# Two attention stages on one core: both score pairs of a step together, and weighted sums whole instead of in halves

## The diff under test

The scores of both pairs of the next step are issued one behind the other, and the small matmuls of the diagonal block follow for both pairs after that. Half of the pieces follow, then the whole weighted sum of the step over all its columns at once, then the other half of the pieces. The waits for free PSUM places, for exponentials and for the copied sum keep their values.

```diff
@@ -760,51 +760,49 @@
                 return pe.matmul(to, HALVES[head_rows(e, HALF_ROWS), f, :], block[head_rows(e, HALF_ROWS), f, :],
                                  start=False, stop=f == 1)
 
-            def scores(t, pair):
+            def scores(t):
+
                 u, s = divmod(t, ns)
                 qc, kb, lo = a.steps[s]
                 g = u % G
-                if s == 0 and pair == 0:
+                if s == 0:
                     pe.wait_ge(a.maxed[g], (u // G + 1) * 64)
                 diagonal = kb * P - qc * CH
                 has = 0 <= diagonal < CH
-                n = 2 * t + pair
-                banks = score_banks(n)
-                if n >= SCORE_PAIRS:
-                    pe.wait_ge(a.exp_done, n - SCORE_PAIRS + 1)
-                for e in range(2):
-                    rows = head_rows(e, R_ALL)
-                    mm = pe.matmul(banks[:, e, lo:CH], KA[rows, g, pair, kb * P:(kb + 1) * P],
-                                   QA[rows, g, pair, qc * CH + lo:(qc + 1) * CH], start=True, stop=not has)
+                for pair in range(2):
+                    n = 2 * t + pair
+                    if n >= SCORE_PAIRS:
+                        pe.wait_ge(a.exp_done, n - SCORE_PAIRS + 1)
+                    for e in range(2):
+                        rows = head_rows(e, R_ALL)
+                        mm = pe.matmul(score_banks(n)[:, e, lo:CH], KA[rows, g, pair, kb * P:(kb + 1) * P],
+                                       QA[rows, g, pair, qc * CH + lo:(qc + 1) * CH], start=True, stop=not has)
+                    if not has:
+                        mm.then_inc(a.score_full, 1)
                 if has:
-                    block = DIST[:, g, pair, :, :] if a.layer == 0 else MASK[:, 0, :, :]
-                    for f in range(2):
-                        for e in range(2):
-                            mm = diagonal_half(banks[:, e, diagonal:diagonal + P], block, e, f)
-                mm.then_inc(a.score_full, 1)
-
-            def weighted(t, part):
-
-
+                    for pair in range(2):
+                        banks = score_banks(2 * t + pair)
+                        block = DIST[:, g, pair, :, :] if a.layer == 0 else MASK[:, 0, :, :]
+                        for f in range(2):
+                            for e in range(2):
+                                mm = diagonal_half(banks[:, e, diagonal:diagonal + P], block, e, f)
+                        mm.then_inc(a.score_full, 1)
+
+            def weighted(t):
                 u, s = divmod(t, ns)
                 qc, kb, lo = a.steps[s]
                 b, g = divmod(u, G)
-                if kb == 0 and part == 1:
-                    return
-                cols = slice(lo, CH) if kb == 0 else (slice(lo, (lo + CH) // 2), slice((lo + CH) // 2, CH))[part]
-                if part == 0 and kb == 0 and 2 * u + qc > 0:
+                if kb == 0 and 2 * u + qc > 0:
                     pe.wait_ge(a.ot_free, 2 * u + qc)
-                if part == 0:
-                    pe.wait_ge(a.exp_done, 2 * t + 2)
+                pe.wait_ge(a.exp_done, 2 * t + 2)
                 last = s + 1 == ns or a.steps[s + 1][0] != qc
                 for h in range(HG):
                     e, pair = divmod(h, 2)
-                    mm = pe.matmul(PS[32 * h:32 * h + VW, OT_BANK, cols],
+                    mm = pe.matmul(PS[32 * h:32 * h + VW, OT_BANK, lo:CH],
                                    V[:, b, kb, (g * HG + h) * VW:(g * HG + h + 1) * VW],
-                                   PR[:, t % 2, 2 * pair + e, cols],
-                                   start=(kb == 0), stop=last and part == 1)
-                if kb == 0 or part == 1:
-                    mm.then_inc(a.pv_done, 1)
+                                   PR[:, t % 2, 2 * pair + e, lo:CH],
+                                   start=(kb == 0), stop=last)
+                mm.then_inc(a.pv_done, 1)
 
             def side(k, item):
                 kind, u, i = item
@@ -839,21 +837,17 @@
             if a.layer == 0:
                 pe.wait_ge(fold_copied, 1)
             total = a.units * ns
-            for pair in range(2):
-                scores(0, pair)
+            scores(0)
             for t in range(total):
                 todo = a.side[t]
                 cut = (len(todo) + 1) // 2
                 if t + 1 < total:
-                    scores(t + 1, 0)
+                    scores(t + 1)
                 for x in todo[:cut]:
                     side(*x)
-                weighted(t, 0)
-                if t + 1 < total:
-                    scores(t + 1, 1)
+                weighted(t)
                 for x in todo[cut:]:
                     side(*x)
-                weighted(t, 1)
             for x in a.side[total]:
                 side(*x)
```

## What the kernel has to compute

```python
x = x + attn_a(layernorm(x))   # full attention with an ALiBi bias
x = x + ffn(layernorm(x))
x = x + attn_b(layernorm(x))   # causal attention with rotary positions
x = x + ffn(layernorm(x))

# either attention, at its core
scores = q @ k.T * scale       # + alibi bias, or -inf above the diagonal
out = softmax(scores) @ v
```

## Baseline

| | us |
|---|---|
| runs, median (lowest to highest) | 1844.09 (1828.53 to 1859.64) |
| profiled execution, its own time | 1830.23 |
| profiled execution, its span | 1828.2 |
| TensorE matmul busy | 1617.5 (88%) |
| TensorE weight load busy | 819.3 (45%) |
| VectorE busy | 1238.0 (68%) |
| ScalarE busy | 964.0 (53%) |
| GpSimd busy | 248.0 (14%) |

### Its profile

One profiled execution on the slowest core, in us unless ns is written; L12 is line 12 of the kernel. 1 busy time (PEld: TensorE's weight loads), 2 busy tenths in 40 slices (PEclk: granted clock), 3 DMA queues, 4 the chain that ended last, 5 costly groups with the idle time before them and its releaser, 6 DMA issues.

```text
span 1828.2 us, 37358 instructions
## 1 busy us (share of the span) xinstructions
PE 1617.5 (88%) x15868; PEld 819.3 (45%) x15868; DVE 1238.0 (68%) x2573; ACT 964.0 (53%) x1136; POOL 248.0 (14%) x282
## 2 busy tenths in 40 slices
PE   3558799999999999999987984679999999999888
PEld 2334344444444444444434552345555555554356
DVE  3328588888888888888804763557777777777033
ACT  1300466666667666666782330045655556556543
POOL 2319982000000000000002441000000000000021
PEclk8655799999999999999998996589999999999889
DMA  8522120000000000000000112101001001000000
GB/s 161 211 101 87 55 106 37 26 24 23 23 23 23 23 23 23 25 26 1 2 2 1 70 73 98 56 9 40 35 32 41 31 35 40 28 26 2 2 18 29
DMA packets 32309, 77.42 MB, mean 42 GB/s; under 512 B 4768, under 2 KB 16304, under 8 KB 27616
## 3 DMA queue, kind: packets, MB, share of 16 engines
q1 hardware_dynamic: 29360, 65.08, 10.4%
q0 software_dynamic: 2784, 9.96, 1.6%
HBM read 55.10 MB, written 20.01 MB: 41 GB/s over the span
## 4 chain that ended last, share of the span: by engine, by line
PE 70%; DVE 11%; SPq 7%; DMA 4%; ACT 4%; issue 3%; POOL 1%; DVEq 0%; ACTq 0%; POOLq 0%
PE PS L802 24%; PE PS L777 17%; PE PS L820 13%; PE PS L760 7%; DVE MX L909 5%; PE PS L324 3%; DMA QA<-MT 2%; ACT WORK L871 2%; PE PS L834 2%; DVE WORK L591 2%; DMA ks<-SPL 1%; SPq L949 1%; SPq L1056 1%; ACT OT L885 1%; SPq L676 1%
## 5 line engine op out<-in xcount | busy, mean ns | idle before, releaser
L909 DVE TENSOR_REDUCE MX<-PS 128x1 f32<-128x512 f32 (+3 forms) x1792 | 1040.1, 628 | 314.9 <-PE PS L760 221.7
L871 ACT ACTIVATE WORK<-PS 128x1024 f32<-128x1024 f32 (+3 forms) x896 | 827.4, 933 | 509.9 <-PE PS L760 368.2
L820 PE MATMUL PS<-KA,QA 50*128 50x512 f32 (+3 forms) x1792 | 519.2, 453 | 34.3 <-SPq L968 22.1
L802 PE MATMUL PS<-WORK,V 128*9 128x256 f32 (+4 forms) x6656 | 506.4, 376 | 13.9 <-ACT OT L885 9.0
L777 PE MATMUL PS<-QA,KA 50*128 50x512 f32 (+3 forms) x1792 | 433.4, 475 | 43.2 <-DMA QA<-MT 40.7
L777 PEld LDWEIGHTS PS<-QA,KA 50*128 50x128 f32 x1792 | 171.7, 185 | 392.6 <-issue 198.4
L820 PEld LDWEIGHTS PS<-KA,QA 50*128 50x128 f32 x1792 | 267.0, 195 | 91.2 <-DVE MX L909 63.4
L760 PE MATMUL PS<-MASK,HALVES 64*128 64x128 bf16 x2048 | 193.7, 227 | 0.0
L802 PEld LDWEIGHTS PS<-WORK,V 128*9 128x9 f32 x6656 | 98.8, 88 | 162.7 <-issue 74.9
L760 PE MATMUL PS<-DIST,HALVES 64*128 64x128 bf16 x2048 | 169.4, 228 | 0.0
L517 POOL TENSOR_TENSOR RS<-VE,HALF 128x4 f32<-128x4 f32 x32 | 32.5, 1015 | 748.0 <-DVE VE L584 748.0
(11 more groups left out here) (73 smaller groups left out, 723.6 us busy)
## 6 DMA issues: line engine op xcount, KB each, us to landing
QA<-qs SPq DMA_DIRECT2D x128, 128.0 KB
KA<-ks SPq DMA_DIRECT2D x64, 256.0 KB
qs<-SPL SPq DMA_DIRECT2D x16, 512.0 KB, 2.7
ks<-SPL SPq DMA_DIRECT2D x16, 512.0 KB, 2.8
WORK<-in_up_w POOLq DMA_DIRECT2D x9, 512.0 KB, 8.9
WORK<-in_down_w POOLq DMA_DIRECT2D x9, 512.0 KB, 4.0
X<-in_x SPq DMA_DIRECT2D x4, 512.0 KB, 6.6
QA<-MT SPq DMA_DIRECT2D x128, 8.0 KB, 1.8
```

Source lines behind the costliest of these rows:

```text
L802: mm = pe.matmul(PS[32 * h:32 * h + VW, OT_BANK, cols], V[:, b, kb, (g * HG + h) * VW:(g * HG + h + 1) * VW], PR[:, t % 2, 2 * pair + e, c ...
L820: mm = pe.matmul(bank_[:, 0:width], QA[rows, g, pair, qt * P:(qt + 1) * P], KA[rows, g, pair, half * CH:half * CH + width], start=True, st ...
L871: nc.scalar.activation(PR[:, t % 2, 2 * pair:2 * pair + 2, lo:CH], score_banks(n)[:, :, lo:CH], ACT.Exp).then_inc(a.exp_done, 1)
L909: nc.vector.tensor_reduce(to, bank_[:, 0:width], AX_X, ALU.max).then_inc(a.side_free, 1)
```

## On the chip

The edit saved 1.9% of the run time.

| | us |
|---|---|
| the kernel of the change, median of 11 runs (lowest to highest) | 1798.8 (1795.68 to 1803.68) |
| the kernel before beside it, median of 10 runs (lowest to highest) | 1837.19 (1828.19 to 1860.28) |
| ratio of undisturbed runs, 95% interval | 0.981 [0.9782, 0.9837] |
| profiled execution of the change, its own time and its span | 1807.43 and 1805.4 |

The change made the kernel 1.9% faster, about 35 us; with an interval from 1.6 to 2.2%, whether the gain is over 2% stays open. The profiled execution stands some 9 us above the median: in its window from 200 to 270 us the granted clock was 0.89, against 0.95 in the trace of before, and one early unit took 55.9 us where the later ones take 47.7.

The account below looks back on a forecast made before the run. TensorE was taken to set the pace in both attentions until another engine paces a step. 50 + 12 - 15 = 47 us, about 52 with ScalarE idle time won back, took 1,829 to 1,777 us, range 1,738 to 1,815.

Parts of the forecast that it names:

- a gain of over 2%: Whole kernel: the case faster by over 2% got 0.64, within 2% 0.27, slower 0.09.
- A weighted sum's start saved per step: Both attentions, TensorE: one whole sum instead of two halves saves 0.13 us on 384 steps not on the first key block, 50 us.
- The 12 us for one switch fewer from pieces to a sum: Both attentions, TensorE: maxima run into a weighted sum once per step, not twice; estimated a quarter of 0.13 us, 12 us.
- The 5 us for the running sum's copy: ScalarE: some idle time after the running sum's copy won back, raising the gain from 47 to about 52 us.
- Putting both diagonals behind both scores saves no TensorE work: Scores and diagonal blocks of both pairs: the new order was claimed to save TensorE nothing, so no term was added.
- VectorE takes back 15 us: First attention, 112 plain steps: four maxima take VectorE 2.58 us, so about 0.03 of 0.16 us is kept; some 15 us lost.
- room for VectorE on diagonal steps and in the causal attention: Diagonal steps and causal attention: VectorE has room, so no loss was deducted from the saving there.
- The rival, scores waiting for exponentials: Second pair's scores wait for the previous step's second exponential: 0.2 us on 448 steps, 90 us, near 1,868 us; slower 0.09.

## Review

### Why the prediction had the direction right and the gain too high

**What set the outcome.** TensorE makes score pieces of 128x512 for the next unit (a batch and four heads), VectorE takes their row maxima, and three PSUM places pass between them. TensorE's savings became time only in part, because its next piece, and with it the weighted sum, has to wait for a place: the wait for full maxima takes back about 46 us of 77. With each maximum taken over every second column, in the kernel of the change and in the one before, the change shortened a unit from 46.66 to 43.96 us in the first attention and from 32.78 to 30.69 in the causal one, 77 us over 16 units each. With full maxima the units went from 48.38 to 47.68 and from 33.46 to 32.18, about 31 us, which is most of the measured 35. Shorter maxima still hold TensorE up, so the whole loss may be larger; no run shows it.

**The forecast.** 1,777 us from 1,829, 52 us faster; measured were 1,798.8 us and a ratio of 0.981, about 35 us. The direction and the range held. The gain was put too high, and the odds too far towards a gain of over 2%. That the time fell into the range owes something to luck: two misses below, a saving that was left out and a loss that was put too small, work against each other.

**A weighted sum's start saved per step: borne out as work of TensorE.** The forecast was 0.13 us on 384 steps. The whole sum takes 0.97 us in the new trace (416.41 to 417.38), against 2 x 0.55 before. The 12 us for one switch fewer from pieces to a sum are not shown: no run takes them apart. The 5 us for the running sum's copy fit what the waits show: 7.9 us of weighted sums waiting for it from 1150 to 1760 us before, none after.

**"Putting both diagonals behind both scores saves no TensorE work": missed.** It priced the diagonals and not the scores. From the first scores of a step to the next piece both pairs now take 0.46 us (414.91 to 415.37). Before, one pair took 0.34, so 0.68 for two:

```profile
409.87 0.50 PE L777 MATMUL PS<-QA,KA 50*128 50x512 f32 x2
...
410.21 0.46 PE L820 MATMUL PS<-KA,QA 50*128 50x512 f32 x2
```

So 0.2 us per step was left out. With it TensorE's own share per step is about 0.33 us. Where no wait for a place takes it back it shows: the plain step with the fifth key block and the first 512 queries took 2.23 us instead of 2.62, and 2.23 with shorter maxima too.

**VectorE takes back 15 us: missed, in mechanism and size.** The prediction read VectorE's limit off its throughput, 2.58 us for four maxima, and let plain steps (no diagonal block) gain 0.03 us. Four maxima in a row take 2.48, and most plain steps of the first attention became slower, 2.81 us instead of 2.62, while VectorE idled 0.32 us in the step. It also saw room for VectorE on diagonal steps and in the causal attention: two diagonal steps take 2.80 and 2.81 us as well, 2.66 with shorter maxima, and 13 of the 46 us are lost in the causal attention. The limit is a ring through the three PSUM places: first piece behind the sum to VectorE 0.53, its maximum and the place given back 0.74, the last piece ahead of the sum 0.56, the whole sum 0.97. When the maxima were shortened, the step fell by just one maximum's shortening (0.74 to 0.48, the step to 2.54), with VectorE idle for 0.95 us per step. With one piece ahead of the sum and three behind, the same ring gives the measured steps of 2.94 us (diagonal blocks on both end pieces) and 2.67 us (on neither), and the kernel took 1808.7 us, no gain. Before the change two pieces stood behind each half sum of 0.55 us and one pair's scores of 0.34, and VectorE's 12 maxima ran with hardly a break for 7.74 us.

There is no fourth place: four score banks, three places and one running sum make eight. The Trainium skill, PSUM — Partial Sum Buffer, Specifications (TRN2), gives 8 banks per partition with 512 FP32 values each; the trace agrees so far that a piece is 128x512 f32. Since the wait for a place stands ahead of the weighted sum in TensorE's order, it delays the sum as well. The Trainium skill, TensorE: Matmul & The Clock Gate, Step-by-step: what each phase is for, says that matmuls keep program order and only weight loads are pulled ahead; for the sum the traces agree, as in every step shown it starts 0.43 to 0.56 us behind the piece that waited. They do not agree for all matmuls: at 422.88 two pieces start, and the four matmuls of their diagonal blocks only at 423.22, although the program has two of these ahead of the second piece.

**The two parts need each other.** Whole sums with the scores left apart took 1909.85 us, 3.6% slower than before; scores together with half sums took 1849.65 us, 0.6% slower. In the first, one pair's scores stand between the sum and the first piece and lengthen the ring to 3.04 us. In the second, both pairs' scores join a half sum in one stretch of 1.11 us without a piece, and the ring takes 2.85 us. In the full change the first pieces come directly behind the sum, and the scores are made while VectorE works on their maxima.

**The rival, scores waiting for exponentials: real but small.** The prediction feared 0.2 us of it on each of 448 steps, 90 us. In the stretch with the causal attention, 1150 to 1760 us, the list of waits has scores waiting 18.7 us for exponentials after the change (what waited for what, us in total, times, longest):

```profile
PE PS L778 <- ACT WORK L865: 18.7, 39, 2.2
```

Before it was 1.9 us, beside 7.9 us of weighted sums waiting for the copy of the running sum, which are gone. The net is about 9 us. From 150 to 1000 us, with the first attention, it is 5.8 us after against 0.3 before. No run took this wait away by itself, so its price in time is argued, not shown. It cannot be the main loss, since shortening the maxima, with nothing changed on ScalarE, raised the change's gain from 31 to 77 us.

### What to carry to other kernels

When a producer feeds a consumer through a few buffers in program order, add up the ring (the link from production to consumption, one consumption, the buffer's return, and all that the producer does until the next item), and not only the consumer's total work. A longer undivided piece of other work on the producer saves its own overhead and lengthens that ring; look first for the longest stretch in which nothing is produced. Where the consumer idles a fixed time in every step while the producer waits for it, the ring is what limits, and moving items about within the same ring gained nothing here.

### What the runs showed of the hardware that was not expected

Two pairs of scores directly behind one another cost less than twice one pair, and what stands ahead of them counts: behind a half sum two pairs took 0.57 us until the next piece (411.42 to 411.99, scores together with half sums), one pair 0.34 (409.87 to 410.21, before); behind two pieces two pairs took 0.46 (414.91 to 415.37, the change). Two exponentials of 1.02 us issued back to back took 1.94 us together (timeline of the change, 412.54, 415.34 and 418.15), where alone each took 1.02.
